# Splitting every matmul into two of 64 weight columns, in a recurrence with a mixture of experts behind it

**Trace summary.** The page is one execution under the profiler, slowest core; times in us unless marked ns, Lnnn a source line. Parts: engine busy times, 40 slices in busy tenths (PEclk is TensorE's granted clock), DMA queues, the critical chain, the costliest instruction groups (busy, mean ns, idle before and its releaser), DMA issues.

```text
span 349.7 us, 11050 instructions
## 1 busy us (share of the span) xinstructions
PE 345.7 (99%) x4815; PEld 275.7 (79%) x4815; DVE 108.3 (31%) x556; ACT 118.8 (34%) x672; POOL 1.1 (0%) x15
## 2 busy tenths in 40 slices
PE   8999999999999999999999999999999999999997
PEld 6678878878787878878878787878878878787776
DVE  1663233232332313233232332313233232332325
ACT  3763333232333333333232333323333232333322
POOL 1000000000000000000000000000000000000000
DMA  7500000000000000000000000000000000000000
GB/s 274 194 1 3 2 6 2 2 6 3 6 2 7 2 2 6 2 7 2 2 6 3 6 2 5 2 4 4 4 4 3 2 7 2 6 2 6 2 2 10
DMA packets 4367, 5.29 MB, mean 15 GB/s; under 512 B 2656, under 2 KB 2912, under 8 KB 4320
## 3 DMA queue, kind: packets, MB, share of 16 engines
q1 hardware_dynamic: 4176, 4.53, 3.8%
q10 hardware_dynamic: 144, 0.07, 0.1%
HBM read 4.07 MB, written 0.52 MB: 13 GB/s over the span
## 4 chain that ended last, share of the span: by engine, by line
PE 98%; DVE 0%; ACT 0%; issue 0%
PE pre L471 38%; PE spare L478 32%; PE y L514 11%; PE z L504 11%; PE pre L460 4%; PE mask L536 1%; PE z L527 1%; PE z L486 0%; PE z L547 0%; ACT mask_one L261 0%; PE z L528 0%; PE y L489 0%; DVE hm_lo L381 0%; DVE busy L425 0%; DVE y_sb L410 0%
## 5 line engine op out<-in xcount | busy, mean ns | idle before, releaser
L471 PEld LDWEIGHTS pre<-state,head_h_sb 128*128 128x128 f32 x1022 | 152.8, 189 | 60.9 <-ACT state L256 23.0
L471 PE MATMUL pre<-state,head_h_sb 128*128 128x2 f32 x1022 | 188.3, 254 | 0.0
L478 PE MATMUL spare<-busy 128*128 128x256 f16 (+2 forms) x1099 | 186.3, 257 | 1.2 <-DVE busy L425 1.2
L256 ACT ACTIVATE state<-pre 128x2 f32<-128x2 f32 x512 | 88.1, 172 | 222.3 <-PE pre L471 222.3
L478 PEld LDWEIGHTS spare<-busy 128*128 128x128 f16 x1099 | 82.0, 104 | 6.1 <-DVE busy L425 1.2
L514 PE MATMUL y<-gm_hi,W_pair 128*128 128x64 f16 x768 | 49.4, 192 | 0.0
L504 PE MATMUL z<-hm_hi,W_pair 128*128 128x64 f16 x768 | 47.1, 192 | 0.0
L504 PEld LDWEIGHTS z<-hm_hi,W_pair 128*128 128x128 f16 x768 | 43.6, 111 | 0.2 <-DVE hm_hi L368 0.2
L514 PEld LDWEIGHTS y<-gm_hi,W_pair 128*128 128x128 f16 x768 | 43.4, 110 | 0.0
L320 DVE CUSTOM_DVE_ANT_0 g_lo<-g,g_hi 128x64 f16<-128x64 f32 x48 | 10.8, 225 | 98.7 <-ACT g L281 98.7
L331 DVE CAST hi<-state 128x32 f16<-128x32 f32 (+2 forms) x48 | 8.4, 175 | 84.9 <-ACT state L256 84.8
(11 more groups left out here) (62 smaller groups left out, 145.1 us busy)
## 6 DMA issues: line engine op xcount, KB each, us to landing
W_sb<-in_W_dram SPq DMA_DIRECT2D x3, 512.0 KB, 4.8
W_sb<-in_W_dram SPq DMA_DIRECT2D x6, 256.0 KB, 6.2
out_dram<-y_sb SPq DMA_DIRECT2D x16, 32.0 KB, 1.5
x_sb<-in_xT_dram SPq DMA_DIRECT2D x1, 480.0 KB, 7.1
b_sb<-in_bias_dram SPq DMA_DIRECT2D x1, 256.0 KB, 7.3
head_x_sb<-in_head_x_dram SPq DMA_DIRECT2D x1, 96.0 KB, 2.3
head_h_sb<-in_head_h_dram ACTq DMA_DIRECT2D x1, 65.0 KB, 2.5
small_sb<-in_small_dram SPq DMA_DIRECT2D x1, 8.0 KB, 7.0
```

The costliest lines, as they stand in the source:

```text
L256: nc.scalar.activation(state[:, q, s, :], pre[:, q, s * B:(s + 1) * B], ACT.Tanh).then_inc(s_ready, 1)
L471: nc.tensor.matmul(pre[:, q, s * B:(s + 1) * B], Wh_sb, last, start=False, stop=True, skip_group_check=True).then_inc(summed, 1)
L478: nc.tensor.matmul(bank[:, 2 * N:2 * N + n], busy[:, 0, :], stream[:, 0:n], start=True, stop=True)
```

**Starting point.**

| | before |
|---|---|
| median of 3 runs (lowest to highest) | 352.9 us (351.93 to 353.07) |
| the profiled execution's own time, its span | 351.72 us, 349.7 us |
| granted TensorE clock, mean | 1.0 |
| PE matmul busy / weight load busy | 345.7 us (99%) / 275.7 us (79%) |
| ScalarE / VectorE busy | 118.8 us (34%) / 108.3 us (31%) |
| step matmuls (line 471), records, mean of one | 1022, 254 ns |
| expert passes (lines 504 and 514), records, mean of one | 2304, 191 to 192 ns |
| constant matmuls (line 478), records, mean of one | 1099, 257 ns |

**Reference program.**

```python
xp = jnp.einsum('bld,de->ble', x, Wx)            # x (2, 512, 128), Wx, Wh (128, 128)
h_new = jnp.tanh(xt + h @ Wh)                    # 512 steps, one after the other; h (2, 128)
...
router_logits = hs @ Wr + br                     # 8 experts
onehot = one_hot(argmax(router_logits))
h = gelu(einsum('bsd,edh->bseh', hs, W1) + b1)   # (8, 128, 384)
y = einsum('bseh,ehd->bsed', h, W2) + b2
x = x + einsum('bsed,bse->bsd', y, onehot)
```

**Change tried.** Every matmul becomes two, of 64 weight columns each, that write output partitions 0 to 63 and 64 to 127; both carry the increment of the semaphore, and the waits count two. A projection piece was 64 weight columns by 32 tokens and becomes 128 by 16, as two matmuls. In slots that hold expert passes the constant columns go from 384, 320 or 256 to 192, 128 or 64 (in the last chunk's projection slots from 448 to 256); each now runs on both halves. The slots that hold no expert pass keep their 512 or 768. The router's matmuls have the 64 tokens' states as their weights, so they are of 64 columns already and stay as they are.

```diff
+TILE, TILES = 64, 2
...
     if s in S_XP:
-        return 256 if c < LAST else 448
-    return 384 if ROOM[s] < 7 else 320
+        return 64 if c < LAST else 256
+    return 192 if ROOM[s] < 7 else 128
...
             def step(t, q, s):
-                act.wait_ge(summed, t + 1)
+                act.wait_ge(summed, TILES * (t + 1))
...
+            def tiled(out, weights, moving, made, **flags):
+                for i in range(TILES):
+                    half = slice(i * TILE, (i + 1) * TILE)
+                    one = nc.tensor.matmul(out[half], weights[:, half], moving, **flags)
+                    if made is not None:
+                        one.then_inc(made, 1)
+
             def project_x(c, q, i):
-                rows, tokens = divmod(i, 2)
-                rows = slice(rows * D // 2, (rows + 1) * D // 2)
-                own = slice(tokens * N // 2, (tokens + 1) * N // 2)
-                nc.tensor.matmul(pre[rows, q, own], Wx_sb[:, rows], x_of(c)[:, own], start=(i % 2 == 0), stop=True,
-                                 skip_group_check=True)
+                own = slice(i * N // len(S_XP), (i + 1) * N // len(S_XP))
+                tiled(pre[:, q, own], Wx_sb, x_of(c)[:, own], None, start=(i == 0), stop=True, skip_group_check=True)
...
-                nc.tensor.matmul(pre[:, q, s * B:(s + 1) * B], Wh_sb, last, start=False, stop=True,
-                                 skip_group_check=True).then_inc(summed, 1)
+                tiled(pre[:, q, s * B:(s + 1) * B], Wh_sb, last, summed, start=False, stop=True, skip_group_check=True)
...
-                    nc.tensor.matmul(bank[:, 2 * N:2 * N + n], busy[:, 0, :], stream[:, 0:n], start=True, stop=True)
+                    tiled(bank[:, 2 * N:2 * N + n], busy[:, 0, :], stream[:, 0:n], None, start=True, stop=True)
...
-                    nc.tensor.matmul(z[:, k % 2, 0:N], W1_pair[:, part % 2, own], (hm_hi, hm_lo)[part // 2][:, e, :],
-                                     start=(e == 0 and part == 0), stop=False)
+                    tiled(z[:, k % 2, 0:N], W1_pair[:, part % 2, own], (hm_hi, hm_lo)[part // 2][:, e, :], None,
+                          start=(e == 0 and part == 0), stop=False)
...
-                    nc.tensor.matmul(y[:, 0:N], W2_pair[:, part % 2, own], (gm_hi, gm_lo)[part // 2][:, k, e, :],
-                                     start=(k == 0 and e == 0 and part == 0), stop=False)
+                    tiled(y[:, 0:N], W2_pair[:, part % 2, own], (gm_hi, gm_lo)[part // 2][:, k, e, :], None,
+                          start=(k == 0 and e == 0 and part == 0), stop=False)
```

More of the change, by code:

```diff
@@ L259, in last_masks @@
                 for half in range(2):
-                    act.wait_ge(mask_copy_made, half + 1)
+                    act.wait_ge(mask_copy_made, TILES * (half + 1))
                     nc.scalar.mul(mask_one[:, half * HALF:(half + 1) * HALF, :], last_mask_copy(half), 1.0)\
                       .then_inc(mask_one_ready, 1)
-                act.wait_ge(onehotT_made, LAST + 1)
+                act.wait_ge(onehotT_made, TILES * (LAST + 1))
                 nc.scalar.mul(onehotT[:, :], z[:, 1, 128:128 + N], UP).then_inc(onehotT_ready, 1)
@@ L273, in ffn_slot @@
                         experts = slice(half * HALF, (half + 1) * HALF)
-                        act.wait_ge(mask_made, 2 * c + half + 1)
+                        act.wait_ge(mask_made, TILES * (2 * c + half + 1))
                         nc.scalar.mul(mask_up[:, experts, :], mask_of(half), UP).then_inc(mask_up_ready, 1)
@@ L277, in ffn_slot @@
                     if s == S_GELU[k]:
-                        act.wait_ge(z_made, KB * c + k + 1)
+                        act.wait_ge(z_made, TILES * (KB * c + k + 1))
                         nc.scalar.activation(g_hi[:, k, :], z[:, k % 2, 0:N], ACT.Gelu, scale=1 / FFN_SCALE)\
@@ L348, in ffn_slot @@
                 if s == S_ROUTE:
-                    dve.wait_ge(logits_made, c + 1)
+                    dve.wait_ge(logits_made, N // TILE * (c + 1))
                     nc.vector.tensor_tensor_reduce(out=logit[:, :], in0=z[0:N, 1, 64:64 + E], in1=br_up[:, :],
@@ L366, in ffn_slot @@
                         experts = slice(half * HALF, (half + 1) * HALF)
-                        dve.wait_ge(mask_made, 2 * c + 1 + half)
+                        dve.wait_ge(mask_made, TILES * (2 * c + 1 + half))
                         nc.vector.scalar_tensor_tensor(hm_hi[:, experts, :], mask_of(half), UP,
@@ L383, in ffn_slot @@
                 elif s == S_HM + 3 and c < LAST:
-                    dve.wait_ge(onehotT_made, c + 1)
+                    dve.wait_ge(onehotT_made, TILES * (c + 1))
                     nc.vector.tensor_scalar(onehotT[:, :], z[:, 1, 128:128 + N], UP, None, ALU.mult)\
@@ L407, in add_residual @@
                     dve.wait_ge(x_loaded, 16)
-                dve.wait_ge(y_made, c + 1)
+                dve.wait_ge(y_made, TILES * (c + 1))
                 dve.wait_ge(stored[q], 8 * (c - q))
@@ L485, in ffn_pass @@
                             pe.wait_ge(onehotT_ready, c + 1)
-                        nc.tensor.matmul(z[:, k % 2, 0:N], b_part[:, k * 128:(k + 1) * 128], onehotT[:, :],
-                                         start=False, stop=True).then_inc(z_made, 1)
-                    else:
-                        nc.tensor.matmul(y[:, 0:N], b_part[:, H:H + D], onehotT[:, :], start=False, stop=True)\
-                          .then_inc(y_made, 1)
+                        tiled(z[:, k % 2, 0:N], b_part[:, k * 128:(k + 1) * 128], onehotT[:, :], z_made,
+                              start=False, stop=True)
+                    else:
+                        tiled(y[:, 0:N], b_part[:, H:H + D], onehotT[:, :], y_made, start=False, stop=True)
                 elif layer == 0:
@@ L525, in ffn_slot @@
                     chunk_lo = lo[:, q, :, :].rearrange("p s b -> p (s b)")
[L526 to L529, removed]
+                    for i in range(N // TILE):
+                        own = slice(i * TILE, (i + 1) * TILE)
+                        for part in range(2):
+                            nc.tensor.matmul(z[own, 1, 64:64 + E], chunk_hi[:, own], Wr_pair[:, part, :],
+                                             start=(part == 0), stop=False)
+                        nc.tensor.matmul(z[own, 1, 64:64 + E], chunk_lo[:, own], Wr_low[:, :], start=False, stop=True)\
+                          .then_inc(logits_made, 1)
                 for half in range(2):
@@ L535, in ffn_slot @@
                             own = onehot[:, 0, half * HALF + e:half * HALF + e + 1]
-                            last = nc.tensor.matmul(mask_of(half)[:, e, :], own.to_broadcast([128, 128]),
-                                                    ident16[:, 0:N], start=True, stop=True)
-                        last.then_inc(mask_made, 1)
+                            tiled(mask_of(half)[:, e, :], own.to_broadcast([128, 128]), ident16[:, 0:N],
+                                  mask_made if e == HALF - 1 else None, start=True, stop=True)
                         if c == LAST:
@@ L542, in ffn_slot @@
                                 own = onehot[:, 0, half * HALF + e:half * HALF + e + 1]
-                                last = nc.tensor.matmul(last_mask_copy(half)[:, e, :], own.to_broadcast([128, 128]),
-                                                        ident16[:, 0:N], start=True, stop=True)
-                            last.then_inc(mask_copy_made, 1)
+                                tiled(last_mask_copy(half)[:, e, :], own.to_broadcast([128, 128]), ident16[:, 0:N],
+                                      mask_copy_made if e == HALF - 1 else None, start=True, stop=True)
                 if s == S_MASK + 2:
-                    nc.tensor.matmul(z[:, 1, 128:128 + N], onehot[:, :, :].rearrange("p i e -> p (i e)"),
-                                     ident16[:, 0:N], start=True, stop=True).then_inc(onehotT_made, 1)
+                    tiled(z[:, 1, 128:128 + N], onehot[:, :, :].rearrange("p i e -> p (i e)"), ident16[:, 0:N],
+                          onehotT_made, start=True, stop=True)
                 for layer, k, e, part in passes_behind(s):
@@ L558, in _ @@
             pe.wait_ge(head_x_loaded, 16)
-            nc.tensor.matmul(pre[:, 0, 0:N], Wx_sb, x_of(0), start=True, stop=True)
+            tiled(pre[:, 0, 0:N], Wx_sb, x_of(0), None, start=True, stop=True)
             for s in range(C):
```

**Estimate beforehand.** The prediction took the chain of steps, 0.64 us a period, to bound the kernel. From 352.9 us it took 36 for the steps and added 2 for the tail: about 319 us, 80% between 296 and 364.

**Effect.** The kernel now needs 9.8% less time.

The changed kernel takes 317.86 us (median of 3 runs, 317.85 to 318.13) against 352.9 us before. The ratio is 0.9016 with a 95% interval of 0.899 to 0.9043. Its profiled execution has a span of 315.6 us, 34.1 less than before, at a granted TensorE clock of 1.0, as before. For the experiments the kernel before was run again, at 352.23 and 352.49 us (medians of 7 runs); the ratios there are against these.

What follows compares the result with a forecast made beforehand.

Steps and rivals of the forecast that it cites:

- 31 to 36 for the steps: Over all 512 steps: the overlapped weight loads save 0.06 to 0.07 us a step, 31 to 36 us.
- the chain of steps sets the time: Whole kernel: matmul, tanh and next load in sequence set a 0.64 us period, 330 us for 512 steps, not TensorE work.
- two tiles let the loads overlap: In the step's matmul: halves side by side save some 0.11 us at best, half to two thirds of it expected.
- its discount: In each step: only 0.06 to 0.07 us expected of 0.11, for program-order issue and the tanh waiting for two increments.
- passes as pairs: In the slot behind the step: expert passes of 31 ns cost up to twice that; 192 fewer constant columns return 0.08 us.
- the end may lose 1 to 3 us: In the tail after the last step: 144 expert passes, now split into pairs, may add 1 to 3 us.
- The other side: In step and slots: halves do not overlap, loads save nothing, 0.05 us more in 375 slots, about 370 us; slower: 0.25.

**Why the prediction was right.**

The forecast was 319 us, the kernel takes 317.86. The main cause is that the two 64-column halves of the step's fp32 matmul load their weights and run side by side on two column tiles of TensorE. A step's matmul fell from 0.38 to 0.28 us, the period from 0.645 to 0.581. The number that shows it: with the two halves on the same column tile, which leaves the second half of the features without its recurrent term, and the rest as in the changed kernel, the kernel took 354.73 us, as long as before the change (352.9). That the sum came within 0.4% is in part luck: it used 36 us, the upper end of its 31 to 36 for the steps, where the plain periods gave 32.7, and a gain of 4.8 us that was not in it made up the rest.

- That the chain of steps sets the time, and not the amount of work on TensorE: right. The changed kernel put 8944 matmul records where 4815 had been and became 10% faster.
- That two tiles let the loads overlap, at most 0.11 us a step, with half to two thirds of it (0.06 to 0.07) to be had: right in the sum. The overlap itself won 0.10 us, nearly all of the best case: the last of the four loads starts 0.066 us after the first, and it had been put at 0.055 to 0.06. The tanh's wait for two increments took back 26 ns: with one increment alone the kernel took 304.36 us. The prediction named that wait as one reason for its discount, but gave it no size. The Trainium skill, page "TensorEngine Tiling (Array Packing)", section "Key Properties", says that different tiles can load weights and multiply in parallel. This case's traces agree, with 0.066 us from the first load to the last on two tiles and about 0.17 on one.
- The term that was left out: 64-wide matmuls among 128-wide ones made the kernel before late, by 0.06 us for each of 60 projection pieces and by 0.09 in each router slot. Of the 37.5 us won between the first and the last tanh, 32.7 come from the plain period and 4.8 from these slots. Too much constant work in them is not the reason: in the kernel before with 64 constant columns there instead of 256 a projection piece cost the same 0.06 us. The same cost decides whether the change pays at all: with the step alone split, and the rest 128 wide, the kernel took 368.36 us, more than before. The Trainium skill, page "TensorEngine Tiling (Array Packing)", section "Key Properties", says that a change of tiling mode drains TensorE. This agrees with the step of that kernel, which starts 0.12 us after its tanh instead of 0.05.
- That passes as pairs would cost up to twice as much, paid for by 192 fewer constant columns: this step failed. Its own numbers did not close either: six passes at twice the cost are 0.19 us more, and 192 columns give back 0.08. In the last chunk, after the last step, a pair of split passes takes 31.6 ns from load to load and a whole pass took 28.8, so a pair costs 10% more and not up to twice as much. With the old constants put back into the changed kernel it took 319.24 us, 0.4% longer, where a full slot would have made it 325 or more. The period came out near 0.58 because the slot had room, not because the fewer columns made it.
- That the end may lose 1 to 3 us to the split passes: the size was right (2.8 us), the cause was not. 2.1 us of it are two stops of TensorE without any wait on a semaphore, beside an instruction count that rose from 11050 to 19308, and the passes themselves are some 0.4 us. The first tanh also starts 0.6 us later, behind the constant matmuls at the start (4.41 us instead of 3.67), but this is not the split's: with the old constants put back, the same 40 split matmuls at the start took 3.76 us, and in the kernel with only the step split the 20 whole ones took 4.45.
- The other side, two halves that do not overlap, at 370 us, which lay above the stated 296 to 364: it did not come. Where the step alone was kept from overlapping, 354.73 us was measured, since its four loads then fill just the time of two whole ones, as the prediction said of that case.

**What to carry to other kernels.**

Where a chain of small matmuls waits for its own result, the weight load is on the chain, and splitting the weights over column tiles shortens it: here the step's loads took 0.20 us together instead of 0.30. It paid only with the whole stream split. With the step alone split the kernel took 368.36 us, and with everything split but the step 605.19 us, most of that through the clock; at full clock, in slots that hold only constants, its period was 0.76 us against 0.645 before. Let only the last tile's matmul increment the semaphore; the second increment cost 26 ns each time here, 13.5 us in all. Before calling filler work free to cut, look at the granted clock: with fewer constants alone, the kernel before went from 352.23 to 459.68 us. Before calling a slot full, put the filler back and measure.

**What the runs showed of the hardware beyond that.**

- Taking constants out cost the clock in one kernel and not in the other. With 192, 128 and 64 constant columns in the slots with expert passes, the kernel of whole 128-column matmuls fell for most of its run to a granted clock of 0.50 (1.2 GHz) and took 459.68 us; the kernel with all matmuls split and the same numbers, each on both tiles, stayed at 1.0. With the step alone whole among split matmuls the clock was 0.50 from 60 us on, at 605.19 us. No run tells which property of the stream lets the clock fall.
- A matmul split over two tiles costs TensorE little more in throughput: 31.6 ns for a pair of passes against 28.8 for a whole one, from load to load, and three constant matmuls of 256 columns take 0.49 us whole and 0.50 as six on two tiles.
